# Conditioning loads of a transformer block on eight cores: bias row inside the weights' transfer, two small loads on ScalarE's queue

## The chip, the cores and the metric

The kernel runs as one program on the 8 cores of one Trainium2 chip, each core with its own share of the batch and its own copy of every weight; the cores exchange nothing. The metric is the device time of the slowest core in microseconds (us), lower is better. A profile shows one execution on the core with the longest span, here core 2.

## The reference, cut to what matters

```
ada = silu(c) @ W_ada + b_ada                       # c: one vector of 288 for each sequence; W_ada: 288 x 1728
shift_a, scale_a, gate_a, shift_m, scale_m, gate_m = split(ada, 6)
h = layernorm(x) * (1 + scale_a) + shift_a          # x: 64 sequences x 64 tokens x 288
x = x + gate_a * attention(h)                       # 16 heads of 18, q, k, v and projection with biases
h = layernorm(x) * (1 + scale_m) + shift_m
x = x + gate_m * (gelu(h @ W_fc1 + b_fc1) @ W_fc2 + b_fc2)
```

Each core computes 8 sequences, which are 512 tokens: four tiles of 128 tokens, handled in two halves of two tiles (`TH = 2`, `NT = 4`). Everything is in float32; the large products are made of high and low parts of the operands, seven partial products for the query, key, value and first MLP products.

## The kernel before, in words

Every engine has its instructions in an order written out by hand, and they meet through semaphores alone.

**Loads.** All large loads are issued by SyncE (SP), in the order of the block that begins at line 253: the conditioning vectors `cond` (96 partitions), the first half of `x` (128 partitions), the bias row of the first conditioning weights (one partition), the first conditioning weights `w_ada_first` (96 partitions of 3 x 576 numbers, 6912 bytes each), the three blocks of the query and key weights, the second half of `x`, the value weights, the bias row of the late conditioning weights (one partition), the late conditioning weights `w_ada_late` (96 partitions of 3 x 1152 numbers, 13824 bytes each), the three blocks of the first MLP weights, the projection weights and, behind two waits, the second MLP weights in three parts. Later SP stores the late conditioning results to a scratch in DRAM (four stores of 8 rows, L280), spreads them back over all tokens (six transfers, L287) and stores the output (eight transfers, L300). GpSimd (POOL) issues two small loads of biases. In the diff's terms `KADA` is 96: the 288 rows of W_ada lie as three chunks on 96 partitions, and the bias is row 96 (the 97th) of the third chunk, whose matmuls take 97 rows against a one in `cond_t`.

**Conditioning.** ScalarE (ACT) takes silu of `cond` (L342). TensorE (PE) first runs 24 matmuls on a constant tile (`keep_warm`, recorded at L860), then waits for `cond`, the ones, the first conditioning weights and the identity, and makes shift and scale of the first norm (L960), which are transposed (L964) and taken to SBUF by VectorE (DVE) (L704, L705). The other four parts of the conditioning (`late_conditioning`, matmuls at L853) wait for `s_ada_late` and stand in PE's order behind the first half's products and the scores of tile 0 (L977 and L978). ACT takes their result at L357.

**First norm.** DVE waits for the first half of `x`, makes its statistics (L497, L514 to L522) and the normalised tiles (L532, L533); PE transposes them (L779); DVE multiplies and adds scale and shift (L545, L548); ACT and DVE split the result in a high and a low part (L373, L554), and PE makes the query and key products (L808). The splits of the weights are ACT's at L351 and POOL's at L323 and L332.

**Behind the late conditioning** stand, in PE's order, the second half's query and key products, the remaining scores, the weighting of values (L896), the projections (L918), and then the MLP (L834 and L937). The gates are first needed at L614.

The change touches SP's and ACT's first instructions, the two bias loads and two wait values of PE.

Of the kernel before, what the change touches and what calls it, by code (L numbers as in the profile page):

```python
# [23 lines left out]
B_ALL, L, C = 64, 64, 288  # L24
# [8 lines left out]
NT = TOK // P  # L33
HALVES = 2
TH = NT // HALVES
# [11 lines left out]
ADA = 6 * C  # L47
KADA = C // 3
# [18 lines left out]
              + [("fc1", 1, c) for c in range(FC)] + [("fc2", 2), ("fc2", 3)])  # L67

def block_program(nc, x, cond, w_ada_first, w_ada_late, b_ada, w_qk, w_v, w_fc1, b_fc1, w_proj, w_fc2, b_fc2, out):  # L70

    ada_d = nc.dram_tensor("ada_scratch", [B, LATE], F32, kind="Internal").ap()

    with ExitStack() as ctx:
        def sb(name, shape, dt=F32):
            return ctx.enter_context(nc.sbuf_tensor(name, shape, dt))

        def sem(name):
            return ctx.enter_context(nc.semaphore(name))
# [17 lines left out]
        cond_t = sb("cond_t", [P, 3, GAP])  # L97
# [3 lines left out]
        wada_first = ada_space[0:KADA + 1, 0:3 * 2 * C].rearrange("p (k n) -> p k n", k=3)  # L101
        wada_late = ada_space[0:KADA + 1, 3 * 2 * C:3 * ADA].rearrange("p (k n) -> p k n", k=3)
# [3 lines left out]
        x_sb = sb("x_sb", [P, NT, C])  # L106
# [39 lines left out]
        s_cond, s_ada_first, s_ada_late = sem("s_cond"), sem("s_ada_first"), sem("s_ada_late")  # L146
        s_x = [sem(f"s_x{g_}") for g_ in range(HALVES)]
# [104 lines left out]

        @block.sync
        def _(sp):
            def load_x(g_):
                tiles = slice(g_ * TH, (g_ + 1) * TH)
                sp.dma_start(x_sb[:, tiles, :], x[:, tiles, :]).then_inc(s_x[g_], 16)

            sp.dma_start(cond_t[0:KADA, :, :], cond).then_inc(s_cond, 16)
            load_x(0)  # L260
            sp.dma_start(wada_first[KADA:KADA + 1, 2, :], b_ada[0:2 * C].unsqueeze(0)).then_inc(s_ada_first, 16)
            sp.dma_start(wada_first[0:KADA, :, :], w_ada_first).then_inc(s_ada_first, 16)
            for n in range(3):
                sp.dma_start(qk_stage[:, n, :], w_qk[n]).then_inc(s_qk_ld[n], 16)
            load_x(1)
            sp.dma_start(v_stage[:, :, :], w_v).then_inc(s_v_ld, 16)
            sp.dma_start(wada_late[KADA:KADA + 1, 2, :], b_ada[2 * C:ADA].unsqueeze(0)).then_inc(s_ada_late, 16)
            sp.dma_start(wada_late[0:KADA, :, :], w_ada_late).then_inc(s_ada_late, 16)
            for n in range(3):
                sp.dma_start(fc1_stage[:, n, :], w_fc1[n]).then_inc(s_fc1_ld[n], 16)  # L270
            sp.dma_start(wproj[:, :, :], w_proj).then_inc(s_proj_ld, 16)
            for n, chunks in enumerate(fc2_groups):
                sp.wait_ge(s_w_lo, 2 if n < 2 else 4)
                sp.wait_ge(s_qkv_lo, 1 if n < 2 else 2)
                sp.dma_start(fc2_stage[n], w_fc2[:, chunks, :]).then_inc(s_fc2_ld[n], 16)

            def store_ada(n, first, last):
                for j in range(first, last):
                    sp.wait_ge(s_ada_row, 1)
                    sp.dma_start(ada_d[:, j * C:(j + 1) * C], ada_sb[j * GAP:j * GAP + B, :]).then_inc(s_ada_stored[n], 16)  # L280

            def spread_ada(dest, col, done):

                count = dest.shape[2]
                for s in range(2):
                    rows = ada_d.rearrange("(t s) n -> s t n", s=2)[s:s + 1, :, col:col + count]
                    sp.dma_start(dest[s * L:(s + 1) * L], rows.to_broadcast([L, NT, count])).then_inc(done, 16)  # L287

            store_ada(0, 0, 1)
            store_ada(1, 1, 4)  # L290
            sp.wait_ge(s_ada_stored[0], 16)
            spread_ada(gate_a, 0, s_gate_a)
            sp.wait_ge(s_ada_stored[1], 16 * 3)
            spread_ada(mod_b, C, s_mod_b)
            spread_ada(gate_b, 3 * C, s_gate_b)

            for t in range(NT):
                for n, part in enumerate(PARTS):
                    sp.wait_ge(s_y, t * len(PARTS) + n + 1)
                    sp.dma_start(out[:, t, part], x_sb[:, t, part]).then_inc(s_out, 16)  # L300
            sp.wait_ge(s_out, 16 * NT * len(PARTS))
# [36 lines left out]

        @block.scalar
        def _(act):  # L340
            act.wait_ge(s_cond, 16)
            nc.scalar.activation(cond_t[0:KADA, :, 0:B], cond_t[0:KADA, :, 0:B], ACT.Silu).then_inc(s_cond_t, 1)  # L342

# [421 lines left out]
        def _(pe):  # L765
# [81 lines left out]
            def late_conditioning():  # L847

                to = claim("ada")
                for k in range(3):  # L850
                    rows = KADA + (k == 2)
                    for j in range(4):
                        last = mm(to[j * GAP:j * GAP + B, 0:C], cond_t[0:rows, k, 0:B], wada_late[0:rows, k, j * C:(j + 1) * C],  # L853
                                  start=k == 0, stop=k == 2)
                last.then_inc(ready["ada"], 1)
# [6 lines left out]
            def scores(p, b):  # L862
                g_ = p // TH
                if b == 0 and p % TH == 0:
                    pe.wait_ge(s_qk, (g_ + 1) * GROUPS)
                if p > 0:
                    pe.wait_ge(s_sub, (p - 1) * 2 + b + 1)
                for c in range(GROUPS):
                    for s in range(2):
                        seq = slice((2 * p + s) * L, (2 * p + s + 1) * L)  # L870
                        at = (c * 2 + s) * L
                        for odd in range(2):
                            r = 2 * b + odd
                            rows = slice(r * GAP, r * GAP + D)
                            last = mm(score[b][odd * L:(odd + 1) * L, at:at + L], qkt[rows, c, 0, seq], qkt[rows, c, 1, seq],  # L875
                                      start=True, stop=True)
                last.then_inc(s_score, 1)
# [66 lines left out]

            pe.wait_ge(s_cond_t, 1)
            pe.wait_ge(s_ones, 3)
            pe.wait_ge(s_ada_first, 32)
            pe.wait_ge(s_ident, 1)
            for first, count in ((0, 4), (4, 2)):
                for k in range(3):  # L950
# [23 lines left out]
            values(1)  # L974
            scores(0, 0)
            scores(0, 1)
            pe.wait_ge(s_ada_late, 32)  # L977
            late_conditioning()  # L978
            q_and_k(1, [0])
            scores(1, 0)  # L980
# [45 lines left out]
def laid_out(x, cond, w_qkv, b_qkv, w_proj, b_proj, w_fc1, b_fc1, w_fc2, b_fc2, w_ada, b_ada):  # L1026
    import numpy as np

    def by_partition(w, chunks):
        return w.reshape(chunks, -1, w.shape[-1]).transpose(1, 0, 2)  # L1030

    def rows_of_rest(w, *others):
        block = np.zeros((P, w.shape[1]), w.dtype)
        for n in range(USED):
            block[n * REM:(n + 1) * REM] = w[2 * P:C]
        for n, row in enumerate(others):
            block[P - REM + n] = row
        return block

    def three_blocks(w, *others):  # L1040
        return np.stack([w[0:P], w[P:2 * P], rows_of_rest(w, *others)])

    heads = w_proj.reshape(H // 2, 2, D, C)
    proj = np.zeros((P, 3, C), w_proj.dtype)
    for odd in range(2):
        proj[0:WIDE, odd] = heads[0:7, odd].reshape(WIDE, C)
        proj[odd * GAP:odd * GAP + D, 2] = heads[7, odd]
    proj[D, 2] = b_proj

    cond_t = np.zeros((CORES, KADA, 3, GAP), cond.dtype)  # L1050
    cond_t[..., 0:B] = cond.reshape(CORES, B, 3, KADA).transpose(0, 3, 2, 1)
    ada = by_partition(w_ada, 3)
    return {"x": x.reshape(CORES, NT, P, C).transpose(0, 2, 1, 3), "cond": cond_t,
            "w_ada_first": ada[:, :, 0:2 * C], "w_ada_late": ada[:, :, 2 * C:ADA], "b_ada": b_ada,
            "w_qk": three_blocks(w_qkv[:, 0:2 * C], *[b_qkv[0:2 * C]] * 2),
            "w_v": three_blocks(w_qkv[:, 2 * C:3 * C], *[b_qkv[2 * C:3 * C]] * 2).transpose(1, 0, 2),
            "w_fc1": three_blocks(w_fc1), "b_fc1": b_fc1.reshape(FC, P).T,
            "w_proj": proj, "w_fc2": by_partition(w_fc2, FC), "b_fc2": b_fc2}
# [23 lines left out]
```

## Time and profile before

| what | value |
|---|---|
| time before, median of 2 runs | 106.36 us (105.4 to 107.32) |
| the profiled execution, its own time | 106.79 us |
| its span, core 2, first to last instruction | 105.0 us |
| spans of the 8 cores | 102.6 to 105.0 us |
| PE busy | 96.6 us, 92% of the span |
| DVE, ACT, POOL busy | 65.1, 52.6, 32.8 us |
| moved by the DMA engines | 10.62 MB, mean 101 GB/s |

The time is 1.8 us more than the span, which is what lies around the first and the last instruction. Core 2 is the slowest of the eight, and all eight run the same program.
### The profile page before, as it was taken

To read this page: it belongs to the slowest core of one execution; us is meant where nothing else is said; L and a number is where in the kernel's file an instruction comes from. 1 tells how busy PE (TensorE), PEld (TensorE's weight loads), DVE (VectorE), ACT (ScalarE), POOL (GpSimd) and SP (SyncE) were. 2 spreads that over 40 slices of the span, in tenths; PEclk is the share of its full clock that TensorE was granted. 3 is DMA by queue.
4 is the path that set the end of the run, shared out by engine and by line. 5 is a ranking of instruction groups with operands and counts; after the bars stand their busy time and mean duration, and the time that the engine had idled before them with its cause. 6 is when DMAs were issued, how large, how long until landed. Compare 5 with 4: busy or idle time off the path is not lost.

```text
span 105.0 us, 2431 instructions; the slowest of 8 cores (102.6 to 105.0 us)
## 1 busy us (share of the span) xinstructions
PE 96.6 (92%) x954; PEld 81.3 (77%) x955; DVE 65.1 (62%) x223; ACT 52.6 (50%) x108; POOL 32.8 (31%) x33
## 2 busy tenths in 40 slices
PE   4998769989998999999999999999999979999970
PEld 1345458978867999987866998678999968999960
DVE  4099999898179253077887996266998226553320
ACT  5000784444936997955560077444981034994000
POOL 6970637300000378889500000005784000000000
PEclk9999995899999999999965559999999999999998
DMA  1999999999400299894000000000000101000011
GB/s 27 198 255 319 330 230 209 312 392 408 173 20 0 49 192 193 202 203 89 0 6 0 0 0 0 0 6 3 0 0 0 56 0 33 30 0 0 18 38 56
DMA packets 5134, 10.62 MB, mean 101 GB/s; under 512 B 672, under 2 KB 2754, under 8 KB 5028
## 3 DMA queue, kind: packets, MB, share of 16 engines
q1 hardware_dynamic: 5060, 10.48, 36.8%
q8 instruction: 7, 0.11, 0.5%
q14 instruction: 3, 0.02, 0.1%
q0 software_dynamic: 64, 0.01, 0.1%
HBM read 9.86 MB, written 0.63 MB: 100 GB/s over the span
## 4 chain that ended last, share of the span: by engine, by line
PE 75%; DVE 16%; ACT 4%; issue 2%; DVEq 0%
PE ring L937 14%; PE ring L834 13%; PE ring L918 8%; PE score L860 7%; PE score L875 6%; PE pv L896 5%; PE ring L844 5%; PE ring L808 5%; PE pt L884 5%; DVE tok L554 2%; DVE wqkv L493 2%; ACT v L385 1%; PE score L779 1%; PE pv L960 1%; DVE newton L521 1%
## 5 line engine op out<-in xcount | busy, mean ns | idle before, releaser
L808 PE MATMUL ring<-tok,wqkv 128*128 128x256 f32 x112 | 16.5, 303 | 1.3 <-ACT tok L373 1.2
L808 PEld LDWEIGHTS ring<-tok,wqkv 128*128 128x128 f32 x112 | 14.9, 206 | 3.1 <-issue 1.9
L834 PE MATMUL ring<-tok,wfc 128*128 128x256 f32 x126 | 15.8, 282 | 0.9 <-ACT tok L409 0.7
L834 PEld LDWEIGHTS ring<-tok,wfc 128*128 128x128 f32 x126 | 14.8, 188 | 2.1 <-issue 1.5
L937 PE MATMUL ring<-wfc,g_hi 128*128 128x288 f32 x72 | 14.4, 294 | 0.0
L337 POOL TENSOR_TENSOR g_lo<-g,g_hi 128x256 fp32r<-128x256 f32 x9 | 7.0, 775 | 21.8 <-ACT g_hi L424 21.6
L332 POOL TENSOR_TENSOR wfc<-fc_stage,wfc 128x1152 fp32r<-128x1152 f32 (+1 forms) x3 | 8.0, 2661 | 17.7 <-ACT wfc L351 17.7
L937 PEld LDWEIGHTS ring<-wfc,g_hi 128*128 128x128 f32 x72 | 11.5, 188 | 0.0
L419 ACT ACTIVATE g<-ring,bfc 128x256 f32<-128x256 f32 x18 | 8.3, 463 | 5.0 <-PE ring L834 4.6
L937 PE MATMUL ring<-wfc,g_lo 128*128 128x288 f32 x36 | 10.6, 294 | 0.0
L860 PE MATMUL score<-warm 128*128 128x512 bf16 x26 | 7.9, 469 | 1.5 <-DVE warm L667 1.5
L918 PE MATMUL ring<-wproj,ot 126*128 126x288 f32 (+1 forms) x24 | 9.1, 508 | 0.1
L875 PE MATMUL score<-qkt 18*64 18x64 f32 x256 | 8.8, 220 | 0.3 <-DVE probs L567 0.3
L875 PEld LDWEIGHTS score<-qkt 18*64 18x64 f32 x256 | 7.8, 133 | 1.5 <-DVE probs L567 0.9
L392 ACT ACTIVATE probs<-probs 128x512 f32<-128x512 f32 x8 | 5.0, 629 | 6.8 <-DVE probs L567 6.8
L424 ACT ACTIVATE g_hi<-g 128x256 fp32r<-128x256 f32 x18 | 7.5, 418 | 0.6
L860 PEld LDWEIGHTS score<-warm 128*128 128x128 bf16 x27 | 3.1, 117 | 5.6 <-issue 2.5
L377 ACT ACTIVATE qkt<-ring 128x512 f32<-128x512 f32 x8 | 4.6, 593 | 4.4 <-PE ring L808 4.4
L918 PEld LDWEIGHTS ring<-wproj,ot 126*128 126x128 f32 (+1 forms) x24 | 4.6, 219 | 3.0 <-issue 1.9
L937 PEld LDWEIGHTS ring<-wfc,g_lo 128*128 128x128 f32 x36 | 6.8, 188 | 0.0
L567 DVE TENSOR_TENSOR probs<-score,row_max 128x512 f32<-128x512 f32 x8 | 5.5, 691 | 1.8 <-PE pt L884 1.6
L760 DVE TENSOR_TENSOR g_lo<-g,g_hi 128x256 fp32r<-128x256 f32 x9 | 3.8, 426 | 3.9 <-ACT g_hi L424 3.9
(118 smaller groups left out, 162.5 us busy)
## 6 DMA issues: line engine op xcount, KB each, us to landing
fc_stage<-in_w_fc SPq DMA_DIRECT2D x3, 576.0 KB, 18.8
ada_space<-in_w_ada_late SPq DMA_DIRECT2D x1, 1296.0 KB
ada_space<-ada_scratch SPq DMA_DIRECT2D x4, 288.0 KB, 8.3
ada_space<-ada_scratch SPq DMA_DIRECT2D x2, 576.0 KB, 10.0
qk_stage<-in_w_qk SPq DMA_DIRECT2D x3, 288.0 KB, 7.4
qk_stage<-in_w_fc SPq DMA_DIRECT2D x2, 432.0 KB, 13.9
ada_space<-in_w_ada_first SPq DMA_DIRECT2D x1, 648.0 KB
x_sb<-in_x SPq DMA_DIRECT2D x2, 288.0 KB, 6.8
```

Of the source, the lines that this page charges most:

```text
L332: pool.tensor_tensor(lo, raw, hi, ALU.subtract).then_inc(s_w_lo, 1)
L337: pool.tensor_tensor(g_lo[:, c, :], g32[:, c % 2, :], g_hi[:, c, :], ALU.subtract).then_inc(s_g_lo[0], 1)
L419: nc.scalar.activation(g32[:, c % 2, :], bank("fc1", g_, c)[:, 0:HT], ACT.Gelu_apprx_tanh, bias=bfc1[:, c:c + 1]).then_inc(s_gelu, 1)
L424: nc.scalar.activation(g_hi[:, c, :], g32[:, c % 2, :], ACT.Copy).then_inc(s_g_hi, 1)
L567: v.tensor_tensor(probs[:, 4 * b:4 * b + 4, :].rearrange("p c (s k) -> p c s k", s=2), score[b][:, :].rearrange("p (c s k) -> p c s k", s= ...
L808: last = mm(to[:, which * HT:(which + 1) * HT], wqkv[:, of_w, cols(which * GROUPS + n)], tok[:, of_tok, half(g_)], start=k == 0, stop=k == ...
L834: last = mm(to[:, 0:HT], wfc1[:, of_w, cols(n)], tok[:, of_tok, half(g_)], start=k == 0, stop=k == len(PASSES) - 1)
L844: last = mm(to[:, 0:C], tok[:, a, cols(t)], wqkv[:, w, QK_WIDE:QK_WIDE + C], start=k == 0, stop=k == len(PASSES) - 1)
L860: mm(place[:, :], warm[:, 0:P], warm[:, :], start=True, stop=True)
L875: last = mm(score[b][odd * L:(odd + 1) * L, at:at + L], qkt[rows, c, 0, seq], qkt[rows, c, 1, seq], start=True, stop=True)
L918: last = mm(to[:, 0:C], ot[0:rows, t % 2, n, :], wproj[0:rows, n, :], start=n == 0, stop=n == 2)
L937: last = mm(to[:, 0:C], a[:, c, cols(t % TH)], wfc2[:, w, c, :], start=False, stop=c == FC - 1 and a is g_lo)
```

## The change

The bias rows lose their own transfers. On the host a 97th row is joined to the conditioning weights, zero in the first two chunks and the bias in the third, so that `w_ada_first` and `w_ada_late` come as 97 rows of the same length. SP begins with the first conditioning weights. `cond` and the first half of `x` are issued by ACT, ahead of its silu. PE waits for 16 instead of 32 on the two semaphores of the conditioning weights.

```diff
-            sp.dma_start(cond_t[0:KADA, :, :], cond).then_inc(s_cond, 16)
-            load_x(0)
-            sp.dma_start(wada_first[KADA:KADA + 1, 2, :], b_ada[0:2 * C].unsqueeze(0)).then_inc(s_ada_first, 16)
-            sp.dma_start(wada_first[0:KADA, :, :], w_ada_first).then_inc(s_ada_first, 16)
+            sp.dma_start(wada_first, w_ada_first).then_inc(s_ada_first, 16)
             for n in range(3):
                 sp.dma_start(qk_stage[:, n, :], w_qk[n]).then_inc(s_qk_ld[n], 16)
-            load_x(1)
+            sp.dma_start(x_sb[:, TH:NT, :], x[:, TH:NT, :]).then_inc(s_x[1], 16)
             sp.dma_start(v_stage[:, :, :], w_v).then_inc(s_v_ld, 16)
-            sp.dma_start(wada_late[KADA:KADA + 1, 2, :], b_ada[2 * C:ADA].unsqueeze(0)).then_inc(s_ada_late, 16)
-            sp.dma_start(wada_late[0:KADA, :, :], w_ada_late).then_inc(s_ada_late, 16)
+            sp.dma_start(wada_late, w_ada_late).then_inc(s_ada_late, 16)
...
         def _(act):
+            act.dma_start(cond_t[0:KADA, :, :], cond).then_inc(s_cond, 16)
+            act.dma_start(x_sb[:, 0:TH, :], x[:, 0:TH, :]).then_inc(s_x[0], 16)
             act.wait_ge(s_cond, 16)
...
-            pe.wait_ge(s_ada_first, 32)
+            pe.wait_ge(s_ada_first, 16)
...
-            pe.wait_ge(s_ada_late, 32)
+            pe.wait_ge(s_ada_late, 16)
...
-    ada = by_partition(w_ada, 3)
+    ada = np.concatenate([by_partition(w_ada, 3), np.zeros((1, 3, ADA), w_ada.dtype)])
+    ada[KADA, 2] = b_ada
```

## Rows read from the trace of the kernel before

**Rows 1.** The page: busy time by engine, and the chain that ended last by engine.

```profile
PE 96.6 (92%) x954; PEld 81.3 (77%) x955; DVE 65.1 (62%) x223; ACT 52.6 (50%) x108; POOL 32.8 (31%) x33
PE 75%; DVE 16%; ACT 4%; issue 2%; DVEq 0%
```

**Rows 2.** The chain in order of time: start us, us, what.

```profile
1.46 7.29 PE score L860 x24
8.76 1.46 PE pv L960 x36
...
11.74 0.43 DVE probs L545
```

**Rows 3.** The timeline of SP's queue: start us, us, engine line op out<-in xcount.

```profile
0.74 0.39 SPq L259 DMA_DIRECT2D cond_t<-in_cond  x1
1.20 0.41 SPq L257 DMA_DIRECT2D x_sb<-in_x  x1
1.66 0.33 SPq L261 DMA_DIRECT2D ada_space<-in_b_ada  x1
2.03 0.33 SPq L262 DMA_DIRECT2D ada_space<-in_w_ada_first  x1
...
5.86 0.33 SPq L268 DMA_DIRECT2D ada_space<-in_w_ada_late  x1
```

**Rows 4.** The timeline of ACT, from the start.

```profile
0.74 1.28 ACT L342 ACT_TABLE_LOAD   x1 [0.74 <-PEq L1071]
2.48 0.22 ACT L342 ACTIVATE cond_t<-cond_t 96x24 f32<-96x24 f32 x1 [0.46 <-DMA cond_t<-in_cond]
```

**Rows 5.** The page: all packets of SP's queue.

```profile
q1 hardware_dynamic: 5060, 10.48, 36.8%
```

**Rows 6.** The DMA view of 33.4 to 36 us: packets by size, issues.

```profile
DMA packets 64, 0.04 MB, mean 14 GB/s; under 512 B 32, under 2 KB 64, under 8 KB 64
ada_scratch<-ada_sb SPq DMA_DIRECT2D x4, 9.0 KB
```

**Rows 7.** The DMA view of 20 to 26 us: the rate, and SP's queue's share of 16 engines.

```profile
DMA packets 737, 2.38 MB, mean 396 GB/s; under 512 B 138, under 2 KB 140, under 8 KB 736
q1 hardware_dynamic: 672, 2.35, 99.8%
```

**Rows 8.** The DMA view of 5 to 8 us, the same lines.

```profile
DMA packets 217, 0.76 MB, mean 252 GB/s; under 512 B 25, under 2 KB 25, under 8 KB 217
q1 hardware_dynamic: 217, 0.76, 101.1%
```

**Rows 9.** Line L853, the late conditioning: duration ns min/median/max, first and last start.

```profile
L853 PE MATMUL ring<-ada_space,cond_t x24: 403/406/410, 28.5 to 29.7; 96*8 96x288 f32 x16, 97*8 97x288 f32 x8
```

**Rows 10.** Stretches: us, busy of PE, PEld, DVE, ACT, POOL, PEclk, DMA, GB/s.

```profile
2.60:5.20 2.60, 2.60 (x7) 0.91 (x6) 0.07 (x2) 0.11 (x1) 2.60 (x5) 1.00 0.95 198
14.00:18.00 4.00, 3.62 (x18) 2.92 (x18) 3.81 (x10) 2.39 (x7) 1.65 (x3) 0.71 0.93 210
25.00:35.00 10.00, 9.72 (x161) 8.21 (x161) 6.17 (x13) 7.18 (x15) 0.00 (x0) 1.00 0.28 104
55.00:65.00 10.00, 10.00 (x93) 8.60 (x93) 8.08 (x31) 3.91 (x7) 0.00 (x0) 0.58 0.00 0
```

**Rows 11.** Lines L351 and L614: first and last start us of the splits and gates.

```profile
L351 ACT ACTIVATE wfc<-fc_stage x3: 1155/1159/1160, 34.6 to 41.1; 128x1152 fp32r<-128x1152 f32 x3
...
L614 DVE TENSOR_TENSOR ring<-ring,ada_space x4: 466/466/466, 48.1 to 71.7; 128x288 f32<-128x288 f32 x4
```

**Rows 12.** The timeline of DVE, core 2: x arrives, and its second tile is normalised.

```profile
5.19 0.82 DVE L497 BATCH_NORM_STATS2 stats<-x_sb 128x6 f32<-128x288 f32 x2 [2.48 <-DMA x_sb<-in_x]
...
10.84 0.37 DVE L533 TENSOR_SCALAR h<-x_sb,moments,rstd 128x96 f32<-128x96 f32 x1
```

**Rows 13.** The timeline of core 3: its x, and its wait for the first conditioning weights.

```profile
4.11 0.82 DVE L497 BATCH_NORM_STATS2 stats<-x_sb 128x6 f32<-128x288 f32 x2 [1.40 <-DMA x_sb<-in_x]
...
10.17 1.51 PE L960 MATMUL pv<-ada_space,cond_t 96*32 96x128 f32 x36 [1.30 <-DMA ada_space<-in_w_ada_first]
```

More of the change, by code:

```diff
@@ L67, with block_program @@
               + [("fc1", 1, c) for c in range(FC)] + [("fc2", 2), ("fc2", 3)])
-def block_program(nc, x, cond, w_ada_first, w_ada_late, b_ada, w_qk, w_v, w_fc1, b_fc1, w_proj, w_fc2, b_fc2, out):
+def block_program(nc, x, cond, w_ada_first, w_ada_late, w_qk, w_v, w_fc1, b_fc1, w_proj, w_fc2, b_fc2, out):
     ada_d = nc.dram_tensor("ada_scratch", [B, LATE], F32, kind="Internal").ap()
@@ L254, in _ @@
         def _(sp):
-            def load_x(g_):
-                tiles = slice(g_ * TH, (g_ + 1) * TH)
-                sp.dma_start(x_sb[:, tiles, :], x[:, tiles, :]).then_inc(s_x[g_], 16)
-            sp.dma_start(cond_t[0:KADA, :, :], cond).then_inc(s_cond, 16)
-            load_x(0)
-            sp.dma_start(wada_first[KADA:KADA + 1, 2, :], b_ada[0:2 * C].unsqueeze(0)).then_inc(s_ada_first, 16)
-            sp.dma_start(wada_first[0:KADA, :, :], w_ada_first).then_inc(s_ada_first, 16)
+            sp.dma_start(wada_first, w_ada_first).then_inc(s_ada_first, 16)
             for n in range(3):
                 sp.dma_start(qk_stage[:, n, :], w_qk[n]).then_inc(s_qk_ld[n], 16)
-            load_x(1)
+            sp.dma_start(x_sb[:, TH:NT, :], x[:, TH:NT, :]).then_inc(s_x[1], 16)
             sp.dma_start(v_stage[:, :, :], w_v).then_inc(s_v_ld, 16)
-            sp.dma_start(wada_late[KADA:KADA + 1, 2, :], b_ada[2 * C:ADA].unsqueeze(0)).then_inc(s_ada_late, 16)
-            sp.dma_start(wada_late[0:KADA, :, :], w_ada_late).then_inc(s_ada_late, 16)
+            sp.dma_start(wada_late, w_ada_late).then_inc(s_ada_late, 16)
             for n in range(3):
@@ L1051, in laid_out @@
     cond_t[..., 0:B] = cond.reshape(CORES, B, 3, KADA).transpose(0, 3, 2, 1)
-    ada = by_partition(w_ada, 3)
+    ada = np.concatenate([by_partition(w_ada, 3), np.zeros((1, 3, ADA), w_ada.dtype)])
+    ada[KADA, 2] = b_ada
     return {"x": x.reshape(CORES, NT, P, C).transpose(0, 2, 1, 3), "cond": cond_t,
-            "w_ada_first": ada[:, :, 0:2 * C], "w_ada_late": ada[:, :, 2 * C:ADA], "b_ada": b_ada,
+            "w_ada_first": ada[:, :, 0:2 * C], "w_ada_late": ada[:, :, 2 * C:ADA],
             "w_qk": three_blocks(w_qkv[:, 0:2 * C], *[b_qkv[0:2 * C]] * 2),
```

## The prediction

> **What bounds the kernel now.** I read the page's busy times and its chain by engine first: TensorE works 92% of the span and holds 75% of the chain [rows 1]. The chain in order of time then shows where the changed part lies. From 1.46 us it runs through 24 warm-up matmuls, and only at 8.76 through the first conditioning matmuls; the first modulation follows at 11.74 [rows 2]. So on this core no load is on the path before 8.7 us. It is nearly so for x: its first half arrives at 5.19, DVE needs 6.0 us for it (5.19 to 10.84 + 0.37 = 11.21) [rows 12], and that ends just ahead of the modulation. On core 3 it is the other way round: x comes at 4.11, but TensorE stands 1.30 us until the first conditioning weights let it start at 10.17 [rows 13]. From 25 us on the stretches show TensorE busy 9.7 of 10 us and more [rows 10]: whatever holds it up there is paid in full. The late conditioning starts at 28.5 [rows 9] without a wait of its own, 76.5 us before the end of the span.
>
> The DMA engines are the second thing to look at, as this is a change of transfers. From 5 to 8 us the sixteen are all busy (101%) at 252 GB/s [rows 8], from 20 to 26 us they are all busy at 396 GB/s [rows 7]. One engine alone thus moves 396 / 16 = 24.8 GB/s, and 252 / 16 = 15.7 GB/s near the start, when (my reading) the loads of all eight cores run at once.
>
> **How a transfer is cut over the engines** is what decides here, and the packets tell it. Between 33.4 and 36 us only the four stores of 8 rows run: 64 packets, 32 of them under 512 B [rows 6]. Four times 8 rows of 1152 B are 32 packets, so the 32 small ones are completions, eight for each store: 8 rows went over 8 engines. The whole queue gives the same sum. The rows of SP's 36 transfers are 4546 data packets (loads 96 + 2x128 + 1 + 96 + 3x128 + 128 + 1 + 96 + 3x128 + 128 + 3x128, stores 4x8, spreads 4x256 + 2x256, output 8x128); the queue had 5060 [rows 5], which leaves 514 completions. Thirty transfers of 64, 96 or 128 partitions on 16 engines give 480, the four stores 32, the two bias rows one each, 2: exactly 514. So each of the 36 was cut in equal shares: 8, 6 or 4 partitions on each of sixteen engines, one on each of eight, or all on one. The change makes both conditioning transfers 97 rows long, and 97 is prime: there is no equal cut but one share of 97. I take it that they go over **one engine** each. The trace has no transfer with a remainder, so it doesn't exclude an uneven cut; that is the first rival.
>
> The Trainium skill has this as a rule (DMA: Bandwidth & Descriptors, section "Why a DMA increments its semaphore by 16 and not by 1"): the generator "picks the largest k ≤ 16 that divides both of those dim sizes", and its example of 127 partitions ends on one engine. By that rule 97 rows go over one. The trace agrees where it can, with 8 completions for 8 rows [rows 6].
>
> **The change part by part.**
> - *First weights.* 97 x 6912 B = 0.670 MB. They were 6 rows for each of 16 engines; now one engine needs 0.670 / 24.8 = 27.1 us. They are issued at 0.74 in place of 2.03 [rows 3]; SP also loses the issues of cond (0.39), x (0.41) and two bias rows (0.33 each, the second taken like the first), and each later load is issued 1.3 to 1.5 us earlier. That is worth nothing, as the queue behind fills faster than it drains. Packets begin about 1.0 us after an issue (my estimate: cond is issued at 0.74 and ACT has its data at 2.48 [rows 4]), so at 1.8. ACT's queue puts its share of cond and x on this engine too, 8 rows of 2304 B and 6 of 384: 0.8 us. The weights land at 1.8 + 27.1 + 0.8 = 29.7, and TensorE starts the first conditioning there instead of at 8.76. At the crowded rate for the first 8 us it would be 3 us later; that is kept for the range.
> - *Between the two.* On that engine SP's queue goes on with its 8 rows of every 128-row load: three query and key blocks (8 x 2304 B each), x's second half (the same), the values (8 x 3456 B), 101 KB, 4.1 us. It is free for the late weights at 33.8.
> - *Late weights.* 97 x 13824 B = 1.341 MB: 54.2 us, landed at **88.0**. By then TensorE has done all that stands ahead: the first half took 28.5 - 8.8 = 19.7 us, so it stands from 29.7 + 19.7 = 49.4. The first delay is wholly inside the second, and it is the second that counts.
> - *What is queued behind that wait.* On TensorE everything from L853 on; on ACT the copy at L357 and all exponentials and splits after the first; on SP the stores. So all that took 76.5 us starts anew at 88.0 in place of 28.5: + 59.5 us. What could be ready early (the first maxima and exponentials of DVE and ACT) gives back little, since TensorE was busy 9.72 of 10 us there [rows 10]; I take 0.3 us.
> - *Behind the late weights on the same engine*: its shares of the first MLP weights (3 x 8 x 4608 B, 4.5 us), projection (1.1) and second MLP weights (3.3), done at 97. The splits need the first at 34.6 - 28.5 = 6.1 us after the late conditioning [rows 11], thus at 94.1, and they are there by 92.5: 1.6 us of cover, and each us beyond it would be paid. The stores' share waits until 97; the gates are wanted at 48.1 - 28.5 = 19.6 after, 107.6. Nothing.
> - *Bias rows.* They ride in the transfers at 6912 and 13824 B, 0.3 and 0.6 us, already in the sums. The matmuls keep their 97 rows. The lower wait values cost nothing.
> - *ACT's two issues*, 0.39 + 0.41 us taken as SP's, put the table load (1.28) at 1.6 and silu at about 2.9 instead of 2.48 [rows 4]. TensorE wants it at 8.7 at the earliest. If the load came ahead of the issues, cond and x would be 1.3 us late, hidden here too: x's 6.0 us of DVE then end near 13, and the weights land at 29.7. Without that cover (the first rival) it would be paid.
> - *TensorE's clock.* After a long stand the engine may get the lower of its two levels, 1.2 GHz instead of 2.4. The trace has no such stand. The nearest rows are 14 to 18 us, at 0.71 behind short stands (0.29 x 4 = 1.2 us lost), and 55 to 65 at 0.58 under full work (4.2 us) [rows 10]. It could also win some of the 4.2 back. I take + 1, near the row that follows a stand, and -4 to +4 for the range.
>
> Sum: 106.8 (the profiled execution; the median of two is 106.4, 0.4 less) + 59.5 - 0.3 + 1 = **167 us**; I say 166 against the median. A rate 5% higher takes 4 us off, the crowded start adds 3.
>
> The skill's page puts an engine at about 27 GiB/s (Specifications), which is 29.0 GB/s; by it the late weights land near 75.5 and the estimate is 154. No stretch read here shows that rate.
>
> **Rivals.**
> - *An uneven cut* (15 shares of 6 and one of 7): not slower. For it: nothing in the trace forbids it. Against: in 36 of 36 transfers the shares are equal. It decides when an engine may take 7 rows. Then the loads stay 16 wide and the question is x, which no longer goes ahead of the weights but beside them: 0.037 + 0.295 + 0.670 MB = 1.0 MB before x is sure to be whole, at 198 GB/s [rows 10] 5.1 us, at 252 GB/s 4.0; x lands between 5.8 and 6.9, up to 1.7 us later than 5.19, and the modulation as much later. Cores like core 3 win their 1.30 us of waiting for weights and lose it to x. Time 106.8 + 0 to 1.7, about 107.3.
> - *One engine, but faster when alone.* The rate of an engine was 15.7 GB/s in one stretch and 24.8 in another, so something shared limits it at least at the start, and fifteen idle neighbours might free more. Against: at 99.8% busy the packets run end to end. At twice the rate the late weights land at 1.8 + 13.5 + 0.4 + 2.0 + 27.1 = 44.8, and the time is 106.8 + 16.3 = 123.
> - *Faster.* With the uneven cut and x landing as before, cores with a wait like core 3's win up to 1.3 us; the slowest core has none. Under 2%.
>
> **How the numbers follow.** One engine at about the seen rate: 0.80. One engine, much faster: 0.07. Uneven cut: 0.13, of which 0.11 within 2%, 0.01 slower, 0.01 faster. About 2% is what a measurement of this kernel can tell from no change. Slower therefore 0.88, same 0.11, faster 0.01. All the weight being on one side, the range is that of the likeliest case, and it leaves out the uneven cut: low end 166 less 6 for a faster engine, 4 for the clock and some of the way to the second rival, 148; high end 166 plus 3 for the crowd, 4 for the clock, 4 for lost cover, 177.
>
> **What would show it.** Right: the completions of the two conditioning transfers fall from 16 to one each; between about 40 and 85 us the sixteen engines are 1/16 busy, near 25 GB/s; TensorE waits some 20 us for the first weights and nearly 40 for the late ones; from L853 to the end it is again 76 us. Wrong: first conditioning before 12 us, or a DMA share far above 0.06 in that stretch. A late landing at 45 speaks for the second rival, x landing at 6 or 7 with conditioning at 9 for the first.

## The result

The changed kernel takes 173.37 us in the median (169.21 to 181.22, 11 runs), the kernel before, timed beside it, 107.11 us; the ratio is 1.597, 95% interval 1.585 to 1.608. In some executions of every kernel some cores are granted a lower clock and the time is longer, so this ratio and those below are made from the executions without that (here 169.2 to 170.5 us), but for e4, which had none such. The profiled execution took 169.82 us with a span of 168.0 us on core 0; the eight spans are 166.1 to 168.0.

The page of the changed kernel opens with the busy times, which answer to [rows 1]; then the packets of all queues by size, the two queues of SP (q1) and ScalarE (q10), and the chain by engine.

```profile
PE 97.1 (58%) x955; PEld 80.7 (48%) x955; DVE 65.0 (39%) x223; ACT 52.6 (31%) x108; POOL 32.7 (19%) x33
...
DMA packets 5102, 10.64 MB, mean 63 GB/s; under 512 B 640, under 2 KB 2722, under 8 KB 4995
...
q1 hardware_dynamic: 4772, 10.16, 21.3%
q10 hardware_dynamic: 256, 0.33, 0.9%
...
PE 40%; another core or an unknown queue 23%; DMA 18%; DVE 14%; issue 2%; ACT 1%; DVEq 0%
```

No engine has noticeably more work than before: TensorE is busy 97.1 us, 96.6 then. What is new is 41% of the chain in which no engine works: 18% named as the first weights' transfer, 23% as an "unknown queue", which is the late weights'. The packets say how the two were cut. Packets under 512 B are cond's 96 rows, 62 packets of GpSimd's two small loads and the completions; the kernel before had 672. Its two conditioning transfers had 16 + 1 completions each, 34 in all. 640 is 672 - 34 + 2: one completion for each 97-row transfer, so one engine.

The chain in order of time (start us, us, what) names both stands; it answers to [rows 2]:

```profile
0.75 30.80 DMA ada_space<-in_w_ada_first
31.54 0.25 issue
31.79 2.79 PE pv L954 x36
...
53.20 38.92 another core or an unknown queue
...
92.17 3.07 PE ring L847 x24
95.23 3.29 PE ring L802 x14
```

L954 is the first conditioning (L960 before), L847 the late one (L853 before, at 28.5 [rows 9]). The timeline of TensorE names what the second stand waits for:

```profile
92.17 3.07 PE L847 MATMUL ring<-ada_space,cond_t 96*8 96x288 f32 x24 [38.96 <-DMA ada_space<-in_w_ada_late]
```

From L847 to the end of the span it is 168.0 - 92.2 = 75.8 us, 76.5 before. The whole loss lies ahead of it: 63.7 us.

The stretches of core 0 (us, busy of the engines, granted clock, share of the 16 DMA engines, GB/s) show the one engine at work:

```profile
24.00:32.00 8.00, 0.21 (x5) 0.24 (x9) 0.00 (x0) 0.00 (x0) 0.00 (x0) 0.50 0.06 26
32.00:40.00 8.00, 7.63 (x54) 5.83 (x47) 3.70 (x10) 4.59 (x13) 2.67 (x2) 0.50 0.07 28
...
64.00:72.00 8.00, 0.00 (x0) 0.00 (x0) 0.00 (x0) 0.00 (x0) 0.00 (x0) 0.50 0.43 126
...
88.00:92.00 4.00, 0.00 (x0) 0.00 (x0) 0.00 (x0) 0.00 (x0) 0.00 (x0) 0.50 0.06 26
```

A share of 0.06 is one of sixteen, and it moves 26 GB/s. The other fifteen stand too, from 24 to about 48 us, though the first MLP weights and the projection weights, 2.2 MB, are still to be loaded. The timeline of SP's queue says why, and the line of the first MLP weights' issues (ns, shortest, median and longest) says which issue it is:

```profile
0.75 0.34 SPq L255 DMA_DIRECT2D ada_space<-in_w_ada_first  x1
1.15 12.66 SPq L257 DMA_DIRECT2D qk_stage<-in_w_qk  x3
...
19.01 2.38 SPq L260 DMA_DIRECT2D ada_space<-in_w_ada_late  x1
21.43 37.55 SPq L262 DMA_DIRECT2D fc_stage<-in_w_fc  x3
...
L262 SPq DMA_DIRECT2D fc_stage<-in_w_fc x3: 4725/5078/27663, 21.4 to 53.9; - x3
```

In the kernel before the same two groups were issued like this:

```profile
2.40 1.68 SPq L264 DMA_DIRECT2D qk_stage<-in_w_qk  x3
...
6.23 2.06 SPq L270 DMA_DIRECT2D fc_stage<-in_w_fc  x3
```

So the three query and key issues take 12.66 us in place of 1.68, and the three of the first MLP weights 37.55 in place of 2.06, one of them 27.66 alone. That SP is held because one engine's backlog has to drain is my reading; what the rows show is that the issues are long only where a 97-row transfer is under way (in e1 the same two groups took 1.46 and 2.46 us), and that the fifteen idle engines get no work meanwhile.

### The profile page after: what moved, and what is told of

Read it like the earlier page. It is cut to its first block, busy times and chain, and to the rows that moved or that the text cites. A ratio compares the mean times of both kernels' runs of the same rounds, so it can differ in the third digit from the quotient of the medians.

```text
span 168.0 us, 2430 instructions; the slowest of 8 cores (166.1 to 168.0 us)
## 1 busy us (share of the span) xinstructions
PE 97.1 (58%) x955; PEld 80.7 (48%) x955; DVE 65.0 (39%) x223; ACT 52.6 (31%) x108; POOL 32.7 (19%) x33
## 4 chain that ended last, share of the span: by engine, by line
PE 40%; another core or an unknown queue 23%; DMA 18%; DVE 14%; issue 2%; ACT 1%; DVEq 0%
DMA ada_space<-in_w_ada_first 18%; PE ring L931 9%; PE ring L828 8%; PE score L869 5%; PE ring L802 5%; PE ring L912 2%; PE pt L878 2%; PE ring L847 2%; PE ring L838 2%; DVE newton L515 2%; PE pv L954 2%; DVE tok L548 1%; DVE rstd L516 1%; PE pv L890 1%
## 5 line engine op out<-in xcount | busy, mean ns | idle before, releaser
L847 PE MATMUL ring<-ada_space,cond_t 96*8 96x288 f32 (+1 forms) x24 | 3.1, 680 | 39.0 <-DMA ada_space<-in_w_ada_late 39.0
L554 DVE TENSOR_REDUCE row_max<-score 128x8 f32<-128x512 f32 x8 | 5.5, 687 | 43.4 <-PE score L869 43.2
L847 PEld LDWEIGHTS ring<-ada_space,cond_t 96*8 96x8 f32 (+1 forms) x24 | 0.7, 121 | 40.4 <-DMA ada_space<-in_w_ada_late 39.1
L802 PE MATMUL ring<-tok,wqkv 128*128 128x256 f32 x112 | 17.2, 314 | 0.4 <-DVE tok L548 0.4
L802 PEld LDWEIGHTS ring<-tok,wqkv 128*128 128x128 f32 x112 | 15.8, 218 | 2.3 <-issue 1.4
L954 PE MATMUL pv<-ada_space,cond_t 96*32 96x128 f32 (+1 forms) x36 | 2.8, 420 | 22.5 <-DMA ada_space<-in_w_ada_first 22.5
L954 PEld LDWEIGHTS pv<-ada_space,cond_t 96*32 96x32 f32 (+1 forms) x36 | 2.4, 169 | 23.0 <-issue 23.0
L351 ACT ACTIVATE ada_sb<-ring,plus_one 104x288 f32<-104x288 f32 x1 | 0.5, 500 | 38.7 <-PE ring L847 38.7
L854 PE MATMUL score<-warm 128*128 128x512 bf16 x27 | 9.3, 516 | 1.5 <-DVE warm L661 1.5
L315 POOL TENSOR_TENSOR wqkv<-qk_stage,wqkv 128x576 fp32r<-128x576 f32 x2 | 2.7, 1335 | 28.7 <-ACT wqkv L345 28.5
```

The source lines that it names most:

```text
L554: v.tensor_reduce(row_max[:, b, :], score[b][:, :].rearrange("p (n k) -> p n k", k=L), AXIS_X, ALU.max).then_inc(s_max, 1)
L802: last = mm(to[:, which * HT:(which + 1) * HT], wqkv[:, of_w, cols(which * GROUPS + n)], tok[:, of_tok, half(g_)], start=k == 0, stop=k == ...
L854: mm(place[:, :], warm[:, 0:P], warm[:, :], start=True, stop=True)
L954: last = mm(mod_rows_ps[at:at + GAP, i // 4, :], cond_t[0:rows, k, :], channels, start=k == 0, stop=k == 2)
```

## The experiments

Theory A: a transfer is cut in equal shares, 97 rows have none but one, so one engine carries both conditioning transfers. Rival B: the order of the loads and the second queue cost the time. The table has, for each core in turn, when DVE starts on x's first half and when TensorE starts the late conditioning, as the mean and the ends of the eight cores' timelines in the profiled execution.

| kernel | x taken, us | late conditioning, us | ratio to before, interval |
|---|---|---|---|
| before | 4.9 (4.1 to 5.6) | 29.6 (28.5 to 31.5) | |
| the change | 9.6 (9.3 to 9.8) | 92.0 (91.4 to 92.7) | 1.597, 1.585 to 1.608 |
| e1 bias rows apart | 8.4 (7.5 to 9.3) | 32.3 (31.4 to 33.4) | 1.023, 1.016 to 1.031 |
| e2 old order, 97 rows | 5.5 (4.5 to 6.3) | 93.8 (92.9 to 94.7) | 1.624, 1.613 to 1.634 |
| e3 only the first 97 rows | 9.8 (9.5 to 10.0) | 57.8 (57.1 to 59.5) | 1.263, 1.255 to 1.271 |
| e4 112 rows | 10.1 (9.0 to 11.1) | 33.1 (31.9 to 35.3) | 1.108, 1.101 to 1.114 |
| e5 only the late 97 rows | 8.3 (7.3 to 9.4) | 67.9 (66.7 to 69.0) | 1.390, 1.367 to 1.413 |
| e6 100 rows | 9.9 (9.1 to 10.9) | 32.8 (32.1 to 34.1) | 1.036, 1.028 to 1.045 |
| e7 112 rows, old order | 5.0 (4.3 to 5.6) | 29.7 (29.1 to 30.7) | 1.010, 0.994 to 1.027 |
| e9 x first on SP | 4.3 (3.7 to 5.0) | 29.5 (28.7 to 30.6) | 0.989, 0.979 to 0.998 |
| e10 query and key held | 7.7 (7.0 to 8.8) | 31.7 (30.7 to 32.8) | 1.024, 1.016 to 1.032 |
| e12 x first on SP, 112 rows | 4.2 (3.8 to 4.6) | 29.3 (28.2 to 30.4) | 0.992, 0.978 to 1.006 |

e8 and e11, the two with warm-up matmuls, are told below with their times. e4's ratio is no measure of the 112 rows, as its slowest core was granted a clock of 0.80 to 0.92 in each of its seven executions (111.5 to 120.6 us); its three cores at 0.967 or 0.968 in the profiled one had spans of 104.7 to 106.6, where the five of e1 at that clock had 104.9 to 106.1, and e7 moves the same 112 rows at 1.010.

**e1: both bias rows in transfers of their own again, the rest as changed.**

```diff
-            sp.dma_start(wada_first, w_ada_first).then_inc(s_ada_first, 16)
+            sp.dma_start(wada_first[KADA:KADA + 1, 2, :], b_ada[0:2 * C].unsqueeze(0)).then_inc(s_ada_first, 16)
+            sp.dma_start(wada_first[0:KADA, :, :], w_ada_first).then_inc(s_ada_first, 16)
```

(and the same for the late weights; TensorE waits for 32 again)

> The changed kernel, with each bias row taken out into a transfer of its own again (96 rows and 1 row), all else as changed: the weights first on SP, cond and x's first half on ScalarE's queue. Theory A (97 rows have no equal cut, so one engine carries them): the loss is gone, 106 to 109 us; what is left is x beside the weights, landing at 5.8 to 6.9 instead of 5.2, worth 0 to 1.7 us. Rival B (the order and the second queue cost the time, the row count nothing): still 165 to 172 us.

108.95 us, ratio 1.023. Of the 60% that the change costs, 57 points go with the 97th row, and B falls. What stays is 2.3%, at the upper end of what was expected, but x missed: it is taken at 8.4, where 5.8 to 6.9 had been expected and the kernel before had 4.9. TensorE pays for it with a stand ahead of the first normalised tile. Core 5, first of the kernel before, then of e1:

```profile
11.81 0.87 PE L779 MATMUL ring<-ident,h 128*128 128x128 f32 x6
```

```profile
14.70 1.85 PE L775 MATMUL ring<-ident,h 128*128 128x128 f32 x6 [3.58 <-DVE h L529]
```

Behind the stand the granted clock is lower. The stretch of 12 to 20 us on the same core, in the same order:

```profile
12.00:20.00 8.00, 6.40 (x32) 4.82 (x32) 7.39 (x21) 4.50 (x13) 5.43 (x6) 0.79 0.99 208
```

```profile
12.00:20.00 8.00, 5.24 (x23) 4.03 (x24) 7.18 (x25) 3.89 (x11) 2.60 (x3) 0.57 0.98 240
```

The clock falls there on all eight cores of e1 and on five of the kernel before. How much of the 2.7 us by which the late conditioning starts later is the stand and how much the clock was not separated. Why x is late at all, e9 and e10 take up.

**e2: the order of before on SP, only the 97 rows kept** (the two issues taken off ScalarE's queue are not shown).

```diff
+            sp.dma_start(cond_t[0:KADA, :, :], cond).then_inc(s_cond, 16)
+            sp.dma_start(x_sb[:, 0:TH, :], x[:, 0:TH, :]).then_inc(s_x[0], 16)
             sp.dma_start(wada_first, w_ada_first).then_inc(s_ada_first, 16)
```

> The kernel before in its order on SP, cond and x first, only with the bias rows inside the 97-row transfers. Theory A: 167 to 171 us, as the change itself, for it holds both 97-row transfers; the first weights land about where they do in the changed kernel (31.5) plus the 1.3 us of the later issue. Rival B: 106 to 108 us.

172.3 us in the profiled execution, just over the 167 to 171 expected, 1.624 of the kernel before. The first conditioning starts at 33.3 to 33.9 on the eight cores, in the changed kernel at 31.3 to 31.9: issued 0.9 us later (1.65 and 0.75), landed 2 us later. The 97 rows alone make the whole loss, in either order.

**e3 and e5: one of the two transfers at 97 rows, the other as 96 and 1.**

> The changed kernel with only the first conditioning weights as 97 rows; the late ones are 96 rows and a bias row apart. Theory A: the first conditioning starts at 31 to 32 instead of 9 to 10, and the late weights, sixteen wide, land soon behind: the shift is 22 to 24 us, time 128 to 132. That would also show that in the changed kernel the first delay is hidden in the second. Rival B: 165 to 172.

> The changed kernel with only the late conditioning weights as 97 rows; the first ones are 96 rows and a bias row apart. Theory A: the first conditioning starts near 9 to 10, the late weights reach their engine about 28 us earlier than in the changed kernel (35.1 there) and land at 62 to 66, so the time is 136 to 142 us. If the two costs simply added up, it would be nearer 145 (170 less 23).

e3 took 134.28 us (128 to 132 expected), e5 148.6 in the median and 146.2 in the profiled execution (136 to 142 expected). Both miss upwards. The chain of e3 (core 6), then that of e5 (core 1):

```profile
0.75 35.61 DMA ada_space<-in_w_ada_first
36.61 2.79 PE pv L955 x36
...
59.52 1.57 PE ring L848 x24
```

```profile
31.94 36.06 another core or an unknown queue
...
68.05 3.07 PE ring L848 x24
```

In e3 the same first transfer lands 5 us later than in the changed kernel (36.4 against 31.5). The difference is the neighbours: with the late weights cut sixteen ways, the other fifteen engines are at work from 25 to 35 us. The DMA view of that stretch of e3, packets and SP's share of the sixteen:

```profile
DMA packets 476, 2.76 MB, mean 276 GB/s; under 512 B 45, under 2 KB 45, under 8 KB 397
q1 hardware_dynamic: 476, 2.76, 97.0%
```

That is 276 / 16 = 17 GB/s for each engine, with all of them busy, against the 26 GB/s of the one beside idle neighbours. Over the whole transfer the one engine had 0.69 MB (0.670 and its 0.021 of cond and x) through in 36.4 - 1.8 = 34.6 us, 20 GB/s. In e5 the late weights' first packet, 13824 B, runs at 11.8 to 14.5 us on the eight cores, where the expectation had put them at their engine near 7 (35.1 less 28); the crowded start, in which all loads run at once, is the likely reason, and from there 1.34 MB takes the 54 us of the prediction. e5 also shows how the two costs go together: without the first one, the late weights land at 67.9 instead of 92.0. The costs are 26% and 39%, 65 together against 60 for both. They very nearly add, which is what e5's expectation gave as its other case (near 145 us): the late weights wait behind the first on the same engine.

**e4 and e6: other row counts.** e4 pads both transfers to 112 rows, e6 to 100; the rows past the bias are zeros that nothing reads. The host's line of e4 (the two SBUF areas grow to 112 rows as well):

```diff
-    ada = np.concatenate([by_partition(w_ada, 3), np.zeros((1, 3, ADA), w_ada.dtype)])
+    ada = np.concatenate([by_partition(w_ada, 3), np.zeros((112 - KADA, 3, ADA), w_ada.dtype)])
```

> The changed kernel with both transfers padded to 112 rows (7 for each of 16 engines), the bias row inside and 15 rows of zeros that no matmul reads. Theory A: 16 engines again, 16 completions for each, time 106 to 109 us although more bytes are moved (0.77 and 1.55 MB instead of 0.67 and 1.34). A rival C, that the joined bias row itself or the partitions past 96 are slow: 150 us and more.

> The changed kernel with 100 rows in both transfers. If the number of engines is the largest up to 16 that divides the rows, it is 10: ten completions each, 10 rows of 6912 B (2.8 us at 24.8 GB/s) and 10 of 13824 B (5.6 us) for an engine instead of 6; 107 to 110 us. If any number of rows that isn't a multiple of 16 goes to one engine: 170 to 176 us.

The packets of the page, first of e4, then of e6:

```profile
DMA packets 5162, 10.95 MB, mean 99 GB/s; under 512 B 670, under 2 KB 2752, under 8 KB 5040
```

```profile
DMA packets 5126, 10.70 MB, mean 93 GB/s; under 512 B 658, under 2 KB 2740, under 8 KB 5016
```

672 - 34 + 32 = 670 and 672 - 34 + 20 = 658: sixteen completions for each transfer of 112 rows, ten for 100. Sixteen does not divide 100, and neither do 15 to 11; ten does. With one for 97 that is the rule of equal shares at three counts, and the first rival of the prediction, an uneven cut, is gone. The Trainium skill states the same rule, with 100 partitions on 10 engines as an example (DMA: Bandwidth & Descriptors, "Why a DMA increments its semaphore by 16 and not by 1"); these rows bear it out. More bytes on sixteen engines beat fewer on one by 59 us at the late conditioning (33.1 against 92.0), and ten engines are there as early as sixteen (32.8). e6 took 110.4 us in the median, at the upper edge of the 107 to 110 expected; e4, at 111.5 and more, was over its 106 to 109 in all executions. In both x comes later still than in e1 (9.9 and 10.1 against 8.4).

**e7: 112 rows in the order of before**, cond and x first on SP.

> The kernel before in its order on SP, with 112 rows in both conditioning transfers and so without the two bias transfers. The bias transfers were one packet each on one engine and two issues of 0.33 us; if they cost nothing, this is 106 to 108 us, the same as before; if a separate bias row held up the first conditioning, up to 1 us faster.

107.93 us, 1.010 of before with 1 inside the interval, and the late conditioning at the same time. Having the bias row inside a well-cut transfer brings nothing that can be measured, and a bias row in a transfer of its own had cost nothing that can be measured.

**e9 and e10: where e1's 2% come from.** e9 is e1 with x's first half back on SP, ahead of the weights, and cond alone on ScalarE's queue. e10 is e1 with SP held until x has landed.

```diff
+            sp.wait_ge(s_x[0], 16)
             for n in range(3):
                 sp.dma_start(qk_stage[:, n, :], w_qk[n]).then_inc(s_qk_ld[n], 16)
```

> The kernel of e1 (bias rows apart), but x's first half back on SP's queue ahead of the weights; only cond stays on ScalarE's queue. Theory D (x is late in e1 because on a queue of its own it takes turns with all that SP has issued): x lands at 4 to 5.5 us instead of 7.5 to 9.3, and the time is 105.5 to 107.5, that of the kernel before. Rival E (the earlier start of SP's other loads or the second queue as such costs the 2%): it stays at 108 to 110.

> The kernel of e1 with x on ScalarE's queue, but SP waits for x to have landed before it issues the query and key weights, so that x has only the first conditioning weights beside it. Theory D: x lands at 5.5 to 7 us (1.0 MB at 200 to 250 GB/s), 1.5 to 3 earlier than in e1; the loads behind come later by as much, so the time is 106.5 to 110 and says little, the landing of x says it. Rival E: x still lands at 7.5 or later.

e9 took 107.07 us, 0.989 of before (0.979 to 0.998), with x taken at 4.3 and the late conditioning back at 29.5. With cond alone on the second queue nothing is lost; it is x's place that costs. e10 took 109.49 us and x came at 7.7, only 0.7 earlier than in e1. That misses the 5.5 to 7 of theory D and is what rival E had forecast for x (7.5 or later). The DMA view of e10 from 1.8 to 7 us, ahead of x's use at 7.12 on that core:

```profile
DMA packets 360, 0.99 MB, mean 191 GB/s; under 512 B 136, under 2 KB 136, under 8 KB 360
...
q1 hardware_dynamic: 113, 0.66, 54.1%
q10 hardware_dynamic: 247, 0.33, 24.1%
```

When x is whole, all of the 0.66 MB of weights has gone too. Cut finer, the same view shows the order: from 3 to 4 us, then from 5 to 6 us.

```profile
q1 hardware_dynamic: 46, 0.32, 104.4%
q10 hardware_dynamic: 2, 0.00, 1.2%
```

```profile
q10 hardware_dynamic: 88, 0.19, 73.0%
q1 hardware_dynamic: 17, 0.03, 13.4%
```

x goes for the most part behind the weights, though ACT issues it at 1.16 us and SP the weights at 1.12. Theory D had the two queues take turns, and the Trainium skill has an engine go round its queues packet by packet (DMA: Bandwidth & Descriptors, "Queues, rings and completion order"). On the loaded engine of the changed kernel the trace agrees, with 8 packets of each queue from 5 to 8 us, where by then only that engine still has packets of cond and x:

```profile
q1 hardware_dynamic: 8, 0.06, 5.5%
q10 hardware_dynamic: 8, 0.01, 1.1%
```

In e10 it does not: 46 packets against 2 are no turns. So what is shown is that x is late behind the weights on a second queue and early ahead of them on SP's (e9), and that the loads behind the weights account for only 0.7 of the 3.5 us. Why x's packets begin so late on the second queue stays open; x there with the weights held back was not run.

**e8 and e11: warm-up matmuls in the second stand**, 150 and 176 of them.

```diff
+            keep_warm(pt_ps[0], 176)
             pe.wait_ge(s_ada_late, 16)
```

> The changed kernel with 150 warm-up matmuls ahead of the wait for the late conditioning weights, so that TensorE works through most of its second stand (53.2 to 92.1 us). The changed kernel ran its late conditioning at the lower clock (24 matmuls in 3.07 us, 1.64 before) and the products behind it (3.29 us, 1.9 before): 2.8 us. If the clock follows the work before it, these come back, 167 us; if the warm-up brings a lower grant later on, as between 55 and 65 us in the kernel before, it stays at 169 to 171.

> As e8, with 176 warm-up matmuls, which at the 32.5 us that 150 took there last until the late weights land (38 us). If the granted clock at the restart follows what TensorE did just before, the 24 late conditioning matmuls take 1.6 to 1.8 us instead of 3.06, and the products behind them 1.9 instead of 3.3. Whether the time falls depends on the stretch behind: e8's granted clock was 0.52 from 120 to 130 us where the changed kernel's was 1.00; if that stays, 169 to 173 us, if it goes, 166 to 168.

e8 took 172.82 us. On seven of its cores the 150 ended 5.1 to 7.3 us before the weights landed, and the late conditioning ran in 3.06 us as without them. On core 7 they took longer, as the granted clock was lower at their start, so that TensorE stood for only 2.08 us, and the restart was at the upper level:

```profile
55.34 34.89 PE L854 MATMUL pt<-warm 128*128 128x512 bf16 x150
92.31 1.64 PE L847 MATMUL ring<-ada_space,cond_t 96*8 96x288 f32 x24 [2.08 <-DMA ada_space<-in_w_ada_late]
```

In e11 they last on all eight cores, and all eight restart at the upper level. Core 0:

```profile
53.38 37.93 PE L854 MATMUL pt<-warm 128*128 128x512 bf16 x172 [0.16 <-issue]
92.25 1.64 PE L847 MATMUL ring<-ada_space,cond_t 96*8 96x288 f32 x24 [0.94 <-DMA ada_space<-in_w_ada_late]
93.82 1.88 PE L802 MATMUL ring<-tok,wqkv 128*128 128x256 f32 x14
```

That is 2.8 us won, 3.07 + 3.29 against 1.64 + 1.88. The time did not fall: 172.57 us, 1.616 of the kernel before, spans from 164.9 to 170.7. The stretches of the slowest core, 0, and then of the fastest, 7, show where it is given back:

```profile
120.00:130.00 10.00, 10.00 (x89) 8.16 (x87) 8.88 (x34) 3.38 (x7) 0.00 (x0) 0.56 0.01 2
```

```profile
120.00:130.00 10.00, 8.45 (x84) 6.93 (x83) 9.25 (x33) 5.43 (x11) 0.00 (x0) 1.00 0.01 2
```

The granted clock falls to 0.56 (both levels within the stretch, 2.4 and 1.2 GHz) behind a long full load, as at 55 to 65 us in the kernel before [rows 10]. It does so on six cores; cores 2 and 7, where it stays at 1.00, have the shortest spans, 165.9 and 164.9, and what decides between them no run shows. The slowest core sets the time. The changed kernel had 1.00 there on all cores.

**e12: what is left of the change without its two costs**: x first on SP, cond on ScalarE's queue, 112 rows.

> What is left of the change when its two costs are taken out: x's first half first on SP, cond alone on ScalarE's queue, the bias rows inside transfers of 112 rows. e9 had the first two with bias rows apart and came to 0.989 of the kernel before; e7 had the 112 rows in the old order and came to 1.010 (interval over 1). If both effects are real and add up, this is at 1.00 of the kernel before, 105 to 107.5 us; x lands at 4 to 5.5 us. A gain of over 2% is not to be had: the slowest core had at most 1.3 us of waiting for these loads.

106.68 us, 0.992 of before (0.978 to 1.006). Neither this nor e9 is a gain of 2%, which is about what can be told from none; e9's interval ends just below 1, in one comparison.

## Why the prediction was right, and where it was not

- **One engine for 97 rows.** Shown: 1 completion each, 16 at 112, 10 at 100, and the loss gone with the 97th row (e1) and there in either order (e2).
- **The rate, 24.8 GB/s.** It was taken from sixteen busy engines and came close by luck of two opposite errors: alone the engine does 26, beside fifteen busy ones 17 (e3, 25 to 35 us). Over each transfer it was 0.69 MB in 31.5 - 1.8 = 29.7 us, 23.3 GB/s, and 1.44 MB in 60.5 us, 23.8.
- **First weights at 29.7**: 31.5. **Late weights at 88.0**: 92.0. The rate makes both, 1.8 and 2.2 us; the crowded start had been kept for the range at 3.
- **"The first delay is wholly inside the second".** True for TensorE's work, which was done by 53 us, but e5 shows that as a statement of cost it fails: without the first transfer the late one lands 24 us earlier. The sum had it right, starting the late transfer at 33.8 behind the first; the sentence did not.
- **The rest, 76.5 us.** 75.8, where 0.3 had been taken off and 1 added for the clock, so 77.2. That sets core 0 against core 2 of the kernel before, its slowest, and it is there that the stretch at 0.58 [rows 10] lies; such a stretch stands on four of its eight cores (2, 4, 5 and 6) and on none of the changed kernel. Over the eight cores the mean is 74.2 us before and 75.3 now, and 73.1 on the four cores without it. So the restart costs some 2 to 3 us (2.8 by e11), and about half of it comes back. The mechanism was named, the size of its two parts not; that the sum of the term, +1, is near the mean of the cores is luck.
- **What would show it.** Missed in part: fifteen idle engines were forecast from 40 to 85 us; they stood from 24 to 48 and again at 88, and had 126 GB/s in between, because SP was held in its issues for 37.55 us and handed the MLP weights on late. I had the issues as short as before, and put nothing down for them. It cost nothing here either, as everything waited for the late weights. The stands of TensorE were 22.5 and 38.9 us (20 and nearly 40).
- **cond and x beside the weights.** Hidden in the change, as forecast, but far later than forecast: silu at 6.6 us (2.9 forecast), x at 9.6, the weights at 31.5. In the uneven-cut rival it was priced at 0 to 1.7 us; e1, where nothing hides it, has x 3.5 us and the late conditioning 2.7 us later, a ratio of 1.023. The term was mis-sized: it took 5.2 as x's landing, core 2's, which is among the late ones of before (mean 4.9), and 1.0 MB as all that moves ahead of x, where e1 had 1.5 MB moved by 8 us. But e10, with only that 1.0 MB, still had x at 7.7, so the rate, 191 GB/s where 198 to 252 had been taken, and the late start of x's packets were in it too.
- **Lone engine twice as fast**: fell, 26 GB/s.
- **The time.** 167 by the sum for a profiled execution, 169.8 measured: the landing of the late weights 4.2 us over (63.7 against 59.5), the rest 1.4 under.

## What to carry to other kernels

Before a row is joined to a transfer, divide its row count: a load of 97 partitions runs on one DMA engine, and the sixteen-fold rate is worth far more than an issue saved; padding to 112 rows restores it and cost nothing measurable (e7). Count the packets under 512 B: their completions tell how many engines each transfer had. A load moved to a second queue gives up its place ahead of the others (x at 8.4 instead of 4.9 us, 2.3% in e1), so what is needed first stays first on one queue.

## What the runs showed of the hardware that was not expected

- While a transfer is on one engine SP itself is held: three issues took 37.55 us instead of 2.06, and the other fifteen engines stood idle for some 24 us.
- The speed of one engine depends on its neighbours: 26 GB/s beside idle ones, 17 beside fifteen busy ones (e3, 25 to 35 us).
- TensorE's restart: behind a stand of 2.1 us (e8, core 7) or none to 0.9 us (e11) the late conditioning ran at the upper level, 1.64 us, behind stands of 5.1 us and more (e8, the change) at the lower, 3.06.
- cond, 37 KB, landed at 6.6 us on ScalarE's queue in the changed kernel (2.48 before [rows 4]), as its six packets on the loaded engine took turns with 6912 B packets; only the warm-up hid it. The timeline of ACT in the changed kernel:

```profile
6.60 0.22 ACT L336 ACTIVATE cond_t<-cond_t 96x24 f32<-96x24 f32 x1 [3.67 <-DMA cond_t<-in_cond]
```
